# A Mamba block's interleaved side work: one projection and one residual addition change places with the work around them

### What does this kernel compute?

```python
def _mamba(x, in_w, conv_w, conv_b, xproj_w, dt_w, dt_b, Alog, Dskip, out_w):
    u, z = split(x @ in_w.T)                       # 384 channels each
    u = silu(causal_depthwise_conv(u, conv_w) + conv_b)
    dt, Bm, Cm = split(u @ xproj_w.T)              # 12, 16, 16
    delta = softplus(dt @ dt_w.T + dt_b)
    dA  = exp(delta * A)                           # 384 channels x 16 states
    dBu = delta * Bm * u
    h_t = dA_t * h_(t-1) + dBu_t                   # the scan over 141 tokens
    y_t = sum_n h_t[:, n] * C_t[n]
    y = (y + u * Dskip) * silu(z)
    return y @ out_w.T
h = h + mamba(layernorm(h)) + flip(mamba_b(flip(layernorm(h))))
```

### Which lines change?

In the passes that have both a pass before and a pass behind (1 to 6), the third projection of u for the next pass moves on TensorE from behind the sum of states in step 1 to ahead of it. The first addition to the residual moves on VectorE from step 3, behind the making of dBu, to step 4, behind the scan and the gating. The second addition stays in step 5.

```diff
@@ TensorE, early_inputs: `late` is behind sum_states, `not late` ahead of it
                 if k == 0 and late:
                     proj_u(*n, 1)
-                if k == 1 and late:
+                if k == 1 and not late:
                     proj_u(*n, 2)
                 if k in (1, 2) and late:
                     conv(it + 1, e, k - 1)
@@ VectorE, group
                         if k in (4, 7, 10):
                             finish(it, d, (k - 4) // MD)
-                        if prev and more and k == 5:
-                            add_out(g - 1 if d == 0 else g, it - 1, 1)
+                        if prev and more and k in (4, 5):
+                            add_out(g - 1 if d == 0 else g, it - 1, k - 4)
...
                             mult_b(it, d, k + 1)
                         if more and k == 2:
                             conv(it + 1, e, e)
-                        if prev and more and k == 3:
-                            add_out(g - 1 if d == 0 else g, it - 1, 0)
                         if more and k == 9:
                             softplus_mult(it + 1, e)
                         mult_c(it, k, not more)
```

### Where does the old version spend its time?

The page is one execution under the profiler, slowest core; times in us unless marked ns, Lnnn a source line. Parts: engine busy times, 40 slices in busy tenths (PEclk is TensorE's granted clock), DMA queues, the critical chain, the costliest instruction groups (busy, mean ns, idle before and its releaser), DMA issues. The chain is left out here.

```text
span 1252.6 us, 18512 instructions
## 1 busy us (share of the span) xinstructions
PE 1024.9 (82%) x6422; PEld 920.2 (73%) x6422; DVE 1020.1 (81%) x938; ACT 779.5 (62%) x2092; POOL 582.8 (47%) x275
## 2 busy tenths in 40 slices
PE   3869869798897978989889898867998189999994
PEld 3747768687876857878787786756886189998984
DVE  1678999999989999999998999999774945555552
ACT  0377997698869779769886977964551023333331
POOL 0003545445454454554554545444440356666663
PEclk9866989999988999999998898878788589999997
DMA  7140322133122242213322233222326512222223
GB/s 206 45 153 1 117 108 75 74 100 125 76 77 75 80 144 77 76 74 118 107 74 77 74 97 129 75 75 79 123 83 175 142 33 36 36 38 38 38 36 78
DMA packets 40498, 107.91 MB, mean 86 GB/s; under 512 B 9411, under 2 KB 27802, under 8 KB 32202
## 3 DMA queue, kind: packets, MB, share of 16 engines
q1 hardware_dynamic: 30766, 97.33, 23.7%
q0 software_dynamic: 8256, 8.64, 4.9%
q10 hardware_dynamic: 1403, 1.01, 0.3%
HBM read 97.74 MB, written 10.17 MB: 86 GB/s over the span
## 5 line engine op out<-in xcount | busy, mean ns | idle before, releaser
L1436 POOL TENSOR_TENSOR work<-work 128x1974 f32<-128x1974 f32 x96 | 417.6, 4350 | 524.1 <-DVE work L1147 524.1
L507 ACT ACTIVATE work<-acts,negA 128x140 f32<-128x140 f32 x1536 | 474.1, 399 | 31.9 <-DVE work L1140 31.6
L1140 DVE TENSOR_TENSOR_SCAN work<-work,px 128x2256 f32<-128x2256 f32 x96 | 465.4, 4848 | 16.9 <-ACT work L507 15.0
L785 PE MATMUL px<-work,ident 128*128 128x141 f32 x2672 | 374.2, 301 | 5.9 <-POOL work L1436 5.8
L785 PEld LDWEIGHTS px<-work,ident 128*128 128x128 f32 x2672 | 365.6, 207 | 7.8 <-POOL work L1436 7.4
L1127 DVE TENSOR_TENSOR px<-acts,work 128x2256 f32<-128x2256 f32 x96 | 241.2, 2512 | 3.0
L698 PE MATMUL pg<-xT,work 96*128 (+1 forms) x368 | 110.7, 449 | 24.8 <-ACT acts L464 14.0
L1420 POOL DMA_INDIRECT sums<-acts,xp_w x43 | 88.7, 2063 | 44.9 <-POOL xp_w L1412 34.9
L698 PEld LDWEIGHTS pg<-xT,work 96*128 96x128 f32 x368 | 73.8, 210 | 47.1 <-issue 30.1
L652 ACT ACTIVATE acts<-pg,acts 128x128 f32<-128x128 f32 x132 | 38.9, 365 | 110.2 <-PE pg L991 110.2
L778 PE MATMUL px<-acts,diagD 128*128 128x141 f32 x192 | 47.9, 334 | 66.3 <-DVE acts L1165 66.3
(11 more groups left out here) (162 smaller groups left out, 1164.6 us busy)
## 6 DMA issues: line engine op xcount, KB each, us to landing
work<-bc_rows SPq DMA_DIRECT2D x64, 1128.0 KB, 8.4
work<-in_W2b SPq DMA_DIRECT2D x8, 579.0 KB, 10.1
work<-in_W1T SPq DMA_DIRECT2D x8, 576.0 KB, 9.4
work<-in_patches SPq DMA_DIRECT2D x1, 2304.0 KB, 17.2
out<-sums SPq DMA_DIRECT2D x1, 1692.0 KB, 7.2
sums<-h SPq DMA_DIRECT2D x1, 1440.0 KB
normalised<-acts SPq DMA_DIRECT2D x2, 480.0 KB
work<-in_patches SPq DMA_DIRECT2D x1, 768.0 KB, 8.5
```

What stands on the lines that cost most here:

```text
L507: last = nc.scalar.activation(rows[:, n, t0:t1], delta[:, s, m, b * L + t0:b * L + t1], ACT.Exp, scale=negA[:, d, m, n:n + 1])
L785: end = nc.tensor.matmul(dst, ident[:, :], X[:, k % 3, n * L:(n + 1) * L], start=False, stop=(n == cm - 1), skip_group_check=True)
L1140: nc.vector.tensor_tensor_scan(x, dec, add, 0.0, ALU.mult, ALU.add).then_inc(scan_d, 1)
L1436: nc.gpsimd.tensor_tensor(x, x, bc[:, b % 2, 1, 0:o], ALU.mult).then_inc(hc_pool, 1)
```

### How fast was the old version?

| | before |
|---|---|
| median of 3 | 1254.5 us (1254.43 to 1254.71) |
| the profiled execution | 1254.43 us, span 1252.6 us |
| TensorE busy | 1024.9 us (82%) |
| VectorE busy | 1020.1 us (81%) |
| ScalarE busy | 779.5 us (62%) |
| GpSimd busy | 582.8 us (47%) |
| VectorE scans, L1140 | 96 of 4848 ns, 465.4 us |
| mean granted TensorE clock | 0.894 |

### Did it help?

Change in run time: +1.3%.

| | before | after |
|---|---|---|
| median | 1254.51 us (1254.43 to 1254.71, 4 runs) | 1270.95 us (1269.36 to 1272.91, 4 runs) |
| ratio | 1 | 1.0132, 95% interval 1.0114 to 1.0149 |
| span of the profiled execution | 1252.6 us | 1267.5 us |
| TensorE busy | 1024.9 us | 1036.4 us |
| mean granted TensorE clock | 0.894 | 0.885 |

The kernel is 16.4 us slower. VectorE does the same work (1020.1 and 1020.9 us busy), so the loss is in its waits. TensorE has the same 6422 instructions and is busy 11.5 us longer, at a lower mean clock.

The account below looks back on a forecast made before the run. The prediction took VectorE to set the pace of the scan stage. It summed +11.4 us for the addition, less 1.3 for the projection, less some 2 given back, to +8 us: 1262.5 us, range 1255.5 to 1270.

Parts of the forecast that it names:

- VectorE sets the pace of the scans, and the change removes no work: Scan stage: VectorE runs a 4.85 us scan and about 3 us of multiplications per step; work is only moved.
- The moved projection as a gain of 1.3 us: Step 1, passes 1 to 6: gating 2 us later, scan's 1.92 us wait gone; about -1.3 us in all.
- the other stand, of 5.5 us: TensorE idle ahead of the second output projection; slower matmuls behind it make the decay 2.8 us late, not 0.9.
- The moved addition as a loss through SiLU and the decay: Second output projection starts later, so SiLU, table loads and decay end later: 1.9 us, six times, +11.4 us.
- Some 2 us given back where a later gating waits for TensorE: Gating of step 7: some 2 us of its 10.2 us of waits for TensorE come back.

### Why was the prediction wrong?

**The main cause.** The change puts TensorE to a stand of about 2.5 us in each of six passes, ahead of the third projection of u, which now waits for ScalarE's copy of the second tile. The granted clock falls to 0.50 (1.2 GHz) in the matmuls behind the stand, and TensorE's work comes late there and again further on in the pass. One edit shows it: twelve matmuls that nothing reads, put into that stand of the changed kernel, bring it from 1270.95 to 1252.99 us, 1.0002 of the time before, with both moves in place. The projection behind them then took 2.14 us at a clock of 1.00 in all six passes, and the second part of the output projection, further on, kept the full clock in five of six. The same matmuls in the kernel before, where TensorE had no stand at that place, made it slower by 15 us (1269.16 us), so they are no gain by themselves.

**VectorE sets the pace of the scans, and the change removes no work.** Right. VectorE was busy 1020.1 us before and 1020.9 us after; its waits in the six changed passes rose from 17.0 to 33.3 us, which is the loss (the passes take 16.8 us longer).

**The moved projection as a gain of 1.3 us.** This step failed. The prediction foresaw that TensorE would stand for the copy, and it counted the projection behind the stand at 2.1 us and the sum of states behind that at 4.5 us, about their lengths at full clock. In the pass that it worked from (it calls it pass 5; counted from 0 it is pass 4), the projection took 4.10 us at a granted clock of 0.50 and the sum 5.46 us at 0.78, and the gating of step 1 waited 4.75 us where 2 us were forecast. In the other five passes the projection took 2.35 to 3.07 us at 0.67 to 0.88. Over six passes that gating waited 13.8 us, and the 6.9 us that the scan of step 2 had waited came back. The term is +6.9 us, not -1.3. With the stand filled the gating waited 2.3 us, which makes the term -4.6 us: by the order alone the move is the gain that was forecast, and a larger one. The same prediction had counted a fallen clock behind the other stand, of 5.5 us, and left it out behind this one.

**The moved addition as a loss through SiLU and the decay.** Right in mechanism, low in size: 14.4 us where 11.4 were forecast. The second part of the output projection starts right behind the addition, the decay comes late by the whole chain, and the scan of step 6 waits 2.2 to 2.5 us a pass, where 1.9 were forecast. The forecast took the middle between full clock in that part (a wait of 0.9 us) and the low clock behind a stand of 5.5 us (2.8 us), and both ends were seen: with the clock at 1.00 in that part (2.19 us) the scan waited 0.8 us; when the addition alone was moved, behind a stand of 5.7 us, the part took 4.0 to 4.15 us and the scan waited 2.6 to 2.8. With both moves the stand was 3.56 us, not 5.5, and the part still took 3.56 to 3.87 us.

**Some 2 us given back where a later gating waits for TensorE.** It was 5.1 us (10.2 before, 5.1 after). The term stood without a row of its own, and the place, which the prediction calls step 10, is step 7.

**Adding the terms.** They aren't independent. Moving the projection alone took 1287.98 us (+34.3), moving the addition alone 1271.3 us (+17.6), both 1270.95 us (+16.4). With the projection alone, the clock also fell to 0.50 half a pass later, in the projection to dt, B and C, which took 4.39 to 5.87 us where it took 3.04 to 4.74 before, and the gating of step 7 waited 26.1 us instead of 10.2. Filling the first stand brought that kernel back to 1255.5 us. With both moves TensorE no longer stands ahead of that later projection, which takes 3.05 us in every pass, and the gating of step 7 waits 5.1 us, so both moves together cost half of what the first costs alone.

The forecast of 1262.5 us was too low by 8.5 us. The terms explain 8.1 of it: 8.2 from the projection and 3.0 from the addition, less 3.1 more than forecast that came back at the gating of step 7.

**What stays open.** Which stands cost the clock isn't settled. With the first stand filled, a later one of 3.6 us was followed by a full clock in five passes of six; unfilled, a stand of the same 3.56 us was followed by 3.87 us at 0.56, and when nine small matmuls cut it to 1.59 us, the 3.87 us at 0.56 remained. A larger filling at that place was not tried. Stands of equal length got unequal clocks within one kernel too: before the change, two stands of 1.95 us ahead of the projection to dt, B and C were followed by 3.05 us at 1.00 in pass 2 and by 4.74 us at 0.64 in pass 6. In the Trainium skill, TensorE: Matmul & The Clock Gate, section "What's actually happening", the clock is said to follow how busy the array has been lately, judged in windows of time that run on freely and don't start anew with the kernel. The rows fit that: a stand of 3.57 us was followed by full clock in passes 1 and 2 of the filled kernel (2.19 us) and by a low one in pass 4 of the changed kernel (3.87 us at 0.56), whose passes are timed differently. No run here shows the windows themselves.

### What carries over to other kernels?

When a reordering makes TensorE wait, price the work behind the wait at half clock too, even if the wait is only 2.5 us, and take the low price only as one end of the range. Look along the whole loop body and not only at the moved instruction: here the larger loss of one move came half a pass later. Before rejecting an order for its time, put idle matmuls into its stand; if the loss goes, it was the clock and not the order. In a place where TensorE doesn't stand such matmuls cost nearly their full length (15 of 17 us here).

### What did the runs show of the hardware?

- In the changed kernel six stands of 2.5 to 2.6 us were followed by matmuls of 2.35 to 4.10 us (granted clock 0.88 to 0.50) that take 2.06 us at full clock. Before the longest of them, in pass 4, TensorE had been busy without a break from 516.00 to 520.04 us, at 1.00. The same stand gives different prices in different passes.
- The low clock comes back at the same place of the loop. In the kernel with the projection alone moved, the projection to dt, B and C ran at 0.50 in five of six passes, behind stands of 3.6 to 3.7 us, and the lengths of passes 2 to 6 were 109.2 us each, within 0.1 us. In the changed kernel the second part of the output projection ran at 0.56 to 0.59 in all six. The Trainium skill describes a loop whose matmuls fall back to half clock behind a wait in every round in TensorE: Matmul & The Clock Gate, section "HAM oscillation — how this bites in real kernels"; the trace agrees, with those five and six passes.
- Twelve fp32 matmuls of 128x128 by 89 columns took 2.81 us at a granted clock of 1.00, 0.23 us each; the trace counts two entries for each (x24).
